# Degree products in three row groups, and a neighbour mask computed from the running count

## The diff under test

The three degree products of a block read their 6 weight and 6 data rows from partitions 0, 32 and 64, each its own copy. For that `WB` is built on 70 partitions, and `degl` is loaded by three DMAs of 6 rows and no longer two of 3 rows. `same` is loaded for blocks 0 and 1 only; for each later block VectorE makes it from `deg_rep` (running count above 1), behind the subtraction, in the step of the block two before it.

```diff
--- before.py
+++ after.py
@@ -17,6 +17,8 @@
 AHEAD = 5
 MORE = 3
 FIRST = 1
+GROUPS = 3
+BR = (GROUPS - 1) * 32 + 6
 SKIP = float(1 << 20)
 EPS = 1e-5
 ROUND = float(3 << 22)
@@ -96,14 +98,14 @@
         zz = sb("zz", [P, SLOTS])
         dd = sb("dd", [P, SLOTS])
         same = [sb(f"same{k}", [P, SLOTS], BF16) for k in range(2)]
-        degl = [sb(f"degl{k}", [6, SLOTS], BF16) for k in range(3)]
+        degl = [sb(f"degl{k}", [GROUPS * 32, SLOTS], BF16) for k in range(3)]
         deg_rep = [sb(f"deg_rep{k}", [P, SLOTS], U16) for k in range(2)]
         rows = [sb(f"rows{k}", [P, SLOTS]) for k in range(2)]
         lnbuf = [sb(f"lnbuf{k}", [P, SUB, P]) for k in range(LN_RING)]
         WA = [sb(f"WA{t}", [P, 3 * P]) for t in range(2)]
         WD = [sb(f"WD{t}", [P, 3 * P]) for t in range(2)]
         WH = [sb(f"WH{t}", [P, 3 * P]) for t in range(2)]
-        WB = [sb(f"WB{t}", [6, 3 * P], BF16) for t in range(2)]
+        WB = [sb(f"WB{t}", [BR, 3 * P], BF16) for t in range(2)]
         bias = [sb(f"bias{t}", [P, 4]) for t in range(2)]
         idw = sb("idw", [P, 2 * P])
         ident = idw[:, 1:P + 1]
@@ -154,7 +156,7 @@
         wih_sb = [over_h1(3 * 2 * P).rearrange("p (g f) -> p g f", g=3) for _ in range(2)]
         whh_sb = [over_h1(3 * P).rearrange("p (g f) -> p g f", g=3) for _ in range(2)]
         wihT = [over_h1(2 * 3 * P).rearrange("p (c g) -> p c g", c=2) for _ in range(2)]
-        bm_rep = [over_h1(2 * 6).rearrange("p (c r) -> p c r", c=2) for _ in range(2)]
+        bm_rep = [over_h1(2 * BR).rearrange("p (c r) -> p c r", c=2) for _ in range(2)]
         bias_f = over_h1(3 * P)
         part = [over_h1(3 * P // 2, BF16) for _ in range(3)]
         rest = [over_h1(3 * P) for _ in range(2)]
@@ -212,6 +214,7 @@
         src_turned = sem("src_turned")
         dst_turned = sem("dst_turned")
         scan_a = sem("scan_a")
+        same_made = sem("same_made")
         scanned = sem("scanned")
         hT_ready = sem("hT_ready")
         r_done = sem("r_done")
@@ -259,6 +262,9 @@
         def tcol(t):
             return slice(t * P, (t + 1) * P)
 
+        def group(i):
+            return slice(32 * i, 32 * i + 6)
+
         def sub_rows(ap, s):
             a = s * P * SUB
             return ap[a:min(N, a + P * SUB), :].rearrange("(p r) f -> p r f", r=SUB)
@@ -308,18 +314,17 @@
             in_row(raw_src[FULL - P:FULL - P + 1, P:P + REM], src[FULL * P:E])
 
             def same_load(g):
-                b, k = g % NB, g % 2
-                if g >= 2:
-                    sp.wait_ge(scan_a, g - 1)
+                b, k = g, g
                 sp.dma_start(same[k][:, :], rows_d[0:1, cols(b)].broadcast_to([P, SLOTS])).then_inc(same_in[k], 16)
 
             def degl_load(g):
                 b, d = g % NB, g % 3
                 if g >= 3:
                     sp.wait_ge(z_done, g - 2)
-                for r in (1, 2):
-                    sp.dma_start(degl[d][3 * (r - 1):3 * r, :],
-                                 rows_d[r:r + 1, cols(b)].broadcast_to([3, SLOTS])).then_inc(degl_in[d], 16)
+                for i in range(GROUPS):
+                    sp.dma_start(degl[d][32 * i:32 * i + 6, :],
+                                 bass.AP(rows_d.tensor, EP + b * SLOTS, [[EP, 2], [0, 3], [1, SLOTS]]))\
+                      .then_inc(degl_in[d], 16)
 
             def deg_load(g):
                 b, k = g % NB, g % 2
@@ -328,7 +333,6 @@
                 sp.dma_start(deg_rep[k][:, :], deg_d[:, cols(b)].broadcast_to([P, SLOTS])).then_inc(deg_in[k], 16)
 
             def row_load(g):
-                same_load(g)
                 deg_load(g)
                 degl_load(g)
 
@@ -517,7 +521,7 @@
 
             def mult_bias(t, to):
                 for c in range(2):
-                    last = nc.tensor.matmul(to[0:6, 0:3 * P], bm_rep[t][:, c, :], wihT[t][:, c, :],
+                    last = nc.tensor.matmul(to[0:BR, 0:3 * P], bm_rep[t][:, c, :], wihT[t][:, c, :],
                                             start=(c == 0), stop=(c == 1))
                 last.then_inc(w_mult, 1)
 
@@ -583,16 +587,16 @@
                 nc.tensor.matmul(psR[:, :], WA[t][:, r_], aT[v][:, :], start=False, stop=False)
                 pe.wait_ge(scanned, g + 1)
                 nc.tensor.matmul(psR[:, :], WD[t][:, r_], dhT[v][:, :], start=False, stop=False)
-                pe.wait_ge(degl_in[d], (g // 3 + 1) * 32)
+                pe.wait_ge(degl_in[d], (g // 3 + 1) * 16 * GROUPS)
                 if b == 0:
                     pe.wait_ge(w_ready, t + 1)
-                nc.tensor.matmul(psR[:, :], WB[t][:, r_], degl[d][:, :], start=False, stop=True).then_inc(r_done, 1)
+                nc.tensor.matmul(psR[:, :], WB[t][group(0), r_], degl[d][group(0), :], start=False, stop=True).then_inc(r_done, 1)
                 if g >= 1:
                     pe.wait_ge(npre_done, g)
-                nc.tensor.matmul(psI[:, :], WB[t][:, n_], degl[d][:, :], start=True, stop=False)
+                nc.tensor.matmul(psI[:, :], WB[t][group(1), n_], degl[d][group(1), :], start=True, stop=False)
                 if g >= 1:
                     pe.wait_ge(z_ready, g)
-                nc.tensor.matmul(psZ[:, :], WB[t][:, z_], degl[d][:, :], start=True, stop=False)
+                nc.tensor.matmul(psZ[:, :], WB[t][group(2), z_], degl[d][group(2), :], start=True, stop=False)
                 if g >= 1:
                     pe.wait_ge(rh_done, g)
                 nc.tensor.matmul(psN[:, :], WH[t][:, 2 * P:3 * P], h, start=True, stop=True).then_inc(n_done, 1)
@@ -862,6 +866,7 @@
             nc.vector.memset(raw_dst[0:1, 0, 0:1], -1).then_inc(pads_set, 1)
             nc.vector.memset(ones_f, 1.0)
             nc.vector.memset(carry[0:1, 0:1], 0.0)
+            nc.vector.memset(sel[0:BR, :], 0.0)
             for a in (f_src, f_dst, near[:, 1, :]):
                 nc.vector.memset(a, 0.0)
             for c in range(2):
@@ -902,7 +907,7 @@
             for t in range(2):
                 for c in range(2):
                     last = nc.vector.tensor_copy(bm_rep[t][:, c, :],
-                                                 bcol[:, 2 * t + c:2 * t + c + 1].broadcast_to([P, 6]))
+                                                 bcol[:, 2 * t + c:2 * t + c + 1].broadcast_to([P, BR]))
             last.then_inc(bm_ready, 1)
             for c in range(2):
                 nc.vector.tensor_scalar(f_head[:, tcol(c)], f_dst[:, tcol(c)], near[:, c, 0:1], None,
@@ -938,7 +943,10 @@
             link(nc.vector.tensor_copy(b_hi, f_deg))
             nc.vector.tensor_tensor(b_lo, f_deg, b_hi, ALU.subtract).then_inc(deg_ready, 1)
             dve.wait_ge(consts, 2)
-            link(nc.vector.tensor_tensor(sel[0:6, 0:3], ident[0:6, 0:3], ident[0:6, 3:6], ALU.add))
+            for i in range(GROUPS):
+                one = ident[group(i), 32 * i:32 * i + 6]
+                last = nc.vector.tensor_tensor(sel[group(i), 0:3], one[:, 0:3], one[:, 3:6], ALU.add)
+            link(last)
 
             def gate_bias(t):
                 i, h = 4 + 3 * t, 10 + 3 * t
@@ -948,27 +956,30 @@
 
             def bias_rows(t, n):
                 if t == 1:
-                    take(bias_f[0:6, :], psV[0:6, 0:3 * P], n)
+                    take(bias_f[0:BR, :], psV[0:BR, 0:3 * P], n)
                 dve.wait_ge(w_taken, n)
                 rem = bias_f
                 for k in range(3):
-                    link(nc.vector.tensor_copy(part[k][0:6, :], rem[0:6, :]))
+                    link(nc.vector.tensor_copy(part[k][0:BR, :], rem[0:BR, :]))
                     if k < 2:
-                        link(nc.vector.tensor_tensor(rest[k][0:6, :], rem[0:6, :], part[k][0:6, :], ALU.subtract))
+                        link(nc.vector.tensor_tensor(rest[k][0:BR, :], rem[0:BR, :], part[k][0:BR, :], ALU.subtract))
                         rem = rest[k]
-                link(nc.vector.tensor_scalar(pick[0][0:6, :], part[0][0:6, :], sel[0:6, 0:1], None, ALU.mult))
-                link(nc.vector.scalar_tensor_tensor(out=pick[1][0:6, :], in0=part[1][0:6, :], scalar=sel[0:6, 1:2],
-                                                    in1=pick[0][0:6, :], op0=ALU.mult, op1=ALU.add))
-                return nc.vector.scalar_tensor_tensor(out=WB[t][:, :], in0=part[2][0:6, :], scalar=sel[0:6, 2:3],
-                                                      in1=pick[1][0:6, :], op0=ALU.mult, op1=ALU.add)
-
-            take(bias_f[0:6, :], psR[0:6, 0:3 * P], 3)
+                link(nc.vector.tensor_scalar(pick[0][0:BR, :], part[0][0:BR, :], sel[0:BR, 0:1], None, ALU.mult))
+                link(nc.vector.scalar_tensor_tensor(out=pick[1][0:BR, :], in0=part[1][0:BR, :], scalar=sel[0:BR, 1:2],
+                                                    in1=pick[0][0:BR, :], op0=ALU.mult, op1=ALU.add))
+                return nc.vector.scalar_tensor_tensor(out=WB[t][:, :], in0=part[2][0:BR, :], scalar=sel[0:BR, 2:3],
```

(17 more changed lines are left out.)

## The computation

```python
deg = segment_sum(ones(E), dst, n_nodes)
has_msg = (deg > 0)[:, None]
for t in range(2):
    m = concat([h[src], h[dst]], -1) @ W_msg[t].T + b_msg[t]
    agg = segment_sum(m, dst, n_nodes)
    gi = agg @ W_ih[t].T + b_ih[t]
    gh = h @ W_hh[t].T + b_hh[t]
    r = sigmoid(ir + hr); z = sigmoid(iz + hz)
    n = tanh(inn + r * hn)
    h = where(has_msg, (1 - z) * n + z * h, h)
out = layernorm(x + h)      # x: [100000, 128], fp32
```

## Baseline

| What | Value |
|---|---|
| Median of 3 runs | 1114.9 us |
| The profiled execution | 1111.45 us, span 1109.7 us, granted clock 0.974 |
| TensorE busy | 1037.3 us, 93% |
| VectorE busy | 866.7 us, 78% |
| ScalarE busy | 763.0 us, 69% |
| GpSimd busy | 790.9 us, 71%, about 0.30 us of issue before each instruction comes on top |
| 200 to 500 us | TensorE 293.9 us, ScalarE 272.1 us, VectorE 248.8 us, DMA share 0.96 to 0.97 |
| Round one's last gather issued | 519.20 us |
| Round two's first gather | 573.88 us, after a wait of 53.7 us for the store of round one's last rows |
| GpSimd's waits | 53.7 us there, 13.8 us for the layer norm's last stores, else hardly any |
| Landing of layer-norm stores and loads, 200 to 500 us | median 7.0 and 7.6 us from issue |
| Degree products, 98 of each | 387, 377 and 379 ns modelled, 6 rows by 128 columns, 512 elements |
| TensorE waits for the sigmoid z, 200 to 500 us | 5.6 us, 7 times |

### Profiler output for the unedited kernel

How to read it: one execution, slowest core, us unless ns; L and a number is a source line. 1 busy time by engine, 2 the same in 40 slices (tenths; PEclk the granted TensorE clock), 3 DMA queues, 4 the chain that set the end, 5 groups by cost and what they waited for, 6 DMA issues and landing times.

```text
span 1109.7 us, 15479 instructions
## 1 busy us (share of the span) xinstructions
PE 1037.3 (93%) x3895; PEld 503.4 (45%) x3895; DVE 866.7 (78%) x2172; ACT 763.0 (69%) x1904; POOL 790.9 (71%) x791
## 2 busy tenths in 40 slices
PE   4899999999999999999959899999999999999990
PEld 2444454445454454544424444444544454454440
DVE  4889988888878888788847887777877877878862
ACT  1396887999988999889957765555556555554331
POOL 6777777777777777775027377777777777777775
PEclk9899999999999999999979999999999999999995
DMA  6799899999999999999867544344334434333310
GB/s 208 240 313 362 286 311 340 314 375 347 318 341 320 362 348 337 323 331 349 294 225 226 168 125 114 115 128 120 116 119 122 116 118 126 117 112 100 104 53 30
DMA packets 125229, 246.04 MB, mean 222 GB/s; under 512 B 25742, under 2 KB 62521, under 8 KB 125140
## 3 DMA queue, kind: packets, MB, share of 16 engines
q1 hardware_dynamic: 96820, 193.47, 50.7%
q0 software_dynamic: 25088, 49.87, 15.3%
q10 hardware_dynamic: 3232, 1.72, 0.6%
HBM read 143.64 MB, written 102.88 MB: 222 GB/s over the span
## 4 chain that ended last, share of the span: by engine, by line
PE 50%; ACT 20%; DVE 18%; issue 7%; DMA 3%; POOL 1%; SPq 1%; ACTq 0%; DVEq 0%; POOLq 0%
ACT lnbuf L771 11%; PE psN L598 5%; DVE st L881 4%; PE psI L599 4%; PE psI L600 4%; PE psR L581 4%; PE psR L583 4%; PE psZ L603 4%; PE psR L585 4%; PE psZ L605 4%; PE psZ L604 4%; PE psV L633 2%; PE psS L558 2%; ACT psV L793 2%; PE psH L619 2%
## 5 line engine op out<-in xcount | busy, mean ns | idle before, releaser
L771 ACT ACTIVATE lnbuf<-lnbuf,small 128x128 f32<-128x128 f32 (+1 forms) x784 | 321.7, 488 | 13.8 <-DVE small L1038 13.7
L445 POOL DMA_INDIRECT srcbuf<-h_rows,pos x196 | 193.1, 985 | 113.2 <-DMA h_rows<-rows 53.7
L477 POOL DMA_INDIRECT out_rows<-h,idx x196 | 201.1, 1026 | 75.6 <-issue 52.5
L445 POOL DMA_INDIRECT dstbuf<-in_x,idx x192 | 194.8, 1015 | 58.5 <-issue 57.0
L445 POOL DMA_INDIRECT srcbuf<-in_x,idx x192 | 192.5, 1003 | 60.0 <-issue 57.0
L757 ACT ACTIVATE rn<-rn,bias 128x512 f32<-128x512 f32 x98 | 70.7, 722 | 127.6 <-DVE rn L1001 127.2
L881 DVE BATCH_NORM_STATS2 st<-lnbuf 128x6 f32<-128x256 f32 x392 | 148.1, 419 | 1.9 <-DMA lnbuf<-in_x 1.8
L745 ACT ACTIVATE rn<-psR,bias 128x512 f32<-128x512 f32 x98 | 66.7, 681 | 93.4 <-PE psR L589 78.1
L977 DVE TENSOR_TENSOR_SCAN aT<-same,aT,psS 128x512 f32<-128x512 bf16 x96 | 122.1, 1272 | 1.8 <-PE psS L558 1.8
L752 ACT ACTIVATE zz<-psZ,bias 128x512 f32<-128x512 f32 x98 | 66.5, 679 | 69.1 <-PE psZ L605 69.1
L1015 DVE TENSOR_TENSOR dd<-zz,dd 128x512 f32<-128x512 f32 x98 | 67.4, 688 | 55.0 <-ACT zz L752 54.9
(11 more groups left out here) (189 smaller groups left out, 1827.2 us busy)
## 6 DMA issues: line engine op xcount, KB each, us to landing
lnbuf<-in_x SPq DMA_DIRECT2D x97, 512.0 KB, 7.4
out_rows<-lnbuf SPq DMA_DIRECT2D x97, 512.0 KB, 6.6
same<-rows_d SPq DMA_DIRECT2D x98, 128.0 KB
deg_rep<-deg_d SPq DMA_DIRECT2D x98, 128.0 KB
h_rows<-srcbuf SPq DMA_DIRECT2D x49, 256.0 KB
xd_spill<-dstbuf SPq DMA_DIRECT2D x49, 256.0 KB, 5.2
h_rows<-rows SPq DMA_DIRECT2D x49, 256.0 KB
dstbuf<-xd_spill SPq DMA_DIRECT2D x49, 256.0 KB, 2.7
```

The costliest lines, as they stand in the source:

```text
L445: nc.gpsimd.indirect_dma_start(out=buf[:, tcol(t)], out_offset=None, in_=rows_of, in_offset=bass.IndirectOffsetOnAxis(ap=index(t), axis=0) ...
L477: nc.gpsimd.indirect_dma_start(out=out, out_offset=bass.IndirectOffsetOnAxis(ap=idx[:, 2, c:c + 1], axis=0), in_=h1[:, tcol(c)], in_offset ...
L771: last = nc.scalar.activation(lnbuf[s % LN_RING][0:n, r, :], lnbuf[s % LN_RING][0:n, r, :], ACT.Identity, bias=small[v][0:n, 4, c:c + 1], ...
```

## Timing with the edit

Run time went up by 1.2%.

The changed kernel took 1129.44 us (median of 4 runs, 1127.98 to 1130.72) against 1115.53 us of the kernel before (4 runs, 1113.62 to 1116.94): ratio 1.0125, 95% interval 1.0105 to 1.0146. It is slower. The profiled executions have spans of 1127.6 and 1109.7 us, 17.9 us apart. The medians are 13.9 us apart: the profiled execution of the kernel before, 1111.45 us, was faster than each of its four timed runs, so differences to its trace come out some 4 us too large.

The account below looks back on a forecast made before the run. The prediction took GpSimd to set the end of the second round and counted TensorE's gain only in the first: 1114.9 - 11 (TensorE) + 3 (late update) + 2 (GpSimd held up) = 1109 us, range 1098 to 1119.

Parts of the forecast that it names:

- What TensorE saves in round two is worth nothing: Second round: GpSimd, busy or issuing for 149.7 of 150 us, sets the end, so TensorE's saving there is mostly worthless.
- The mask may hold up GpSimd, 2 us: Second round: making the mask on VectorE may delay GpSimd a little, 2 us lost.
- the 0.2 to 0.6 us allowed: VectorE, each block: estimated time to make the mask, mostly while it waits for the sigmoid.
- In round one TensorE's gain counts, 11 us: First round: overlapping degree products save 0.44 us a block, at most 22 us; half counted because of sigmoid waits.
- The 3 us for late square roots: VectorE's mask delays the update where VectorE also has the square roots: 3 us lost.
- VectorE waits 1 us a block for the running count, 1125 us: Most first-round blocks: the mask waits for its degree row, delaying the update; some 20 us net added, 1125 us.
- The side: The whole kernel: the outcome slower, given a chance of 0.20.

## Looking back

### Why the prediction was wrong

The prediction said 1109 us, faster; the kernel went from 1115.53 to 1129.44 us. It summed 11 us won and 3 lost in round one and 2 us lost in round two. In the traces round one lost 7.4 us and round two 10.5. By medians, which are steadier than single traces, the kernel with the groups in round one alone (mask loaded, three loads) is 5.5 us slower than before (1119.80 against 1114.28 us) and the changed kernel, with them in both rounds and the mask on VectorE, another 9.6. Point by point.

**The main cause.** In the second round GpSimd sets the pace, with eight indirect transfers to start a block, and one that begins while VectorE runs an instruction with two SBUF tensor inputs takes longer by nearly all that is left of that instruction. How many begin so depends on how VectorE's instructions lie against GpSimd's starts. The row groups shorten TensorE's block from 10.25 to 9.82 us, VectorE's instructions move against GpSimd's starts, and more of them meet: the excess of GpSimd's second-round instructions over their undisturbed length (945 ns a gather, 985 ns a scatter) rose in sum from 15.9 to 28.6 us, and the second round from 528.3 to 538.8 us. 71 starts of the kernel before fell under such an instruction, with 11.6 of its 15.9 us; in the changed kernel 117 did, with 25.2 of its 28.6 us. With the three products back in one row group in the second round alone, it took 528.9 us; with the row groups there alone, 538.9 us. With two of VectorE's four such instructions given an input in PSUM in the second round, it took 530.4 us, and the kernel 1119.00 us. The direction was not to be read from the block's length: with the update gate's product moved behind others, at 10.33 us a block, the excess was 37.4 us, and with the mask on VectorE and the products as before, at the 10.25 us of before, 25.0 us. Nothing in the kernel before secures that it met so few. The timeline of the changed kernel shows single meetings (GpSimd and VectorE alone: start us, us):

```profile
731.58 0.68 DVE L1206 TENSOR_TENSOR h<-psH,dstbuf 128x512 f32<-128x512 f32 x1
...
732.03 1.00 POOL L481 DMA_INDIRECT out_rows<-h,idx  x1 [0.30 <-issue]
...
732.98 0.68 DVE L1025 TENSOR_TENSOR dd<-h,rn 128x512 f32<-128x512 f32 x1
733.33 1.17 POOL L481 DMA_INDIRECT out_rows<-h,idx  x1 [0.30 <-issue]
733.57 0.28 DVE L996 TENSOR_SCALAR same<-deg_rep 128x512 bf16<-128x512 uint16 x1
734.71 0.69 DVE L1032 TENSOR_TENSOR dd<-zz,dd 128x512 f32<-128x512 f32 x1 [0.86 <-ACT zz L756]
734.81 1.45 POOL L481 DMA_INDIRECT out_rows<-h,idx  x1 [0.30 <-issue]
```

The scatter of 732.03 begins under a sum with one PSUM input and takes 1.00 us. That of 733.33 begins with 0.33 us left of a subtraction of two SBUF tensors and takes 1.17. That of 734.81 begins with 0.59 us left of a product of two and takes 1.45. The longer the rest, the longer the start. Over both rounds of eight traces (all kernels but the two with loads issued last), by how much of the VectorE instruction is left when GpSimd's begins, to the nearest 0.1 us:

| Two SBUF inputs, left to run | 0.1 us | 0.2 | 0.3 | 0.4 | 0.5 | 0.6 |
|---|---|---|---|---|---|---|
| GpSimd instructions | 341 | 170 | 143 | 190 | 189 | 232 |
| mean excess, us | 0.01 | 0.08 | 0.18 | 0.27 | 0.37 | 0.48 |

Of 582 that began under a VectorE instruction of the same size with one PSUM input none was over 0.1 us longer, and the mean was 0.006 us. The Trainium skill, "SBUF — State Buffer", section "Who interferes with whom", says that a VectorE instruction with two SBUF inputs contends with a GpSimd instruction that reads SBUF, and one with at most one SBUF input outside the two-port modes does not; the traces agree, 0.48 us against 0.006 us.

**"What TensorE saves in round two is worth nothing."** The prediction read that GpSimd sets the second round, and that was right. The step that failed is that an engine off the limit was taken to be free to speed up, and GpSimd's time to stay as it was but for 2 us. TensorE's shorter block moved the instructions of VectorE against GpSimd's starts, and that limit grew: 10.5 us.

**"The mask may hold up GpSimd, 2 us."** The mechanism exists, but it is small, and what the mask cost came another way. The mask takes VectorE 300 ns, inside the 0.2 to 0.6 us allowed. In four of the eight traces it is there, and 40 of GpSimd's instructions began with 0.15 to 0.25 us of it left: they were 0.07 us longer on average, as those are (0.08 us) that begin with as much left of an instruction with two SBUF inputs. But few meet it: in the second round of the changed kernel 8 starts, with 0.5 us in all. Where the mask began inside a GpSimd instruction that no VectorE instruction with two SBUF inputs met at its start, some 125 times, the excess was 0.01 us on average. The larger price came with a shift of the other instructions: with the mask alone the kernel took 1122.29 us, ratio 1.0073, and the excess was 25.0 us at blocks of 10.25 us, 19.5 us of it under the count product and the update's instructions. That the mask moved them is inferred from these rows. The same page of the Trainium skill says that an instruction in a two-port mode, which `tensor_scalar` can enter, locks GpSimd out for its whole length. The starts under the mask agree with it; the price is small because the mask is short and seldom met.

**"In round one TensorE's gain counts, 11 us."** The block is 0.43 us shorter where nothing waits, as forecast, and after six blocks the changed kernel led by 2.8 us. Then it lost more than it won: its first gather of round two came at 581.26 us, 7.4 us late in the two traces. Two things that the prediction named or left out are seen. It waits more for the sigmoid z, 23.4 us up to 565 us where the kernel before waited 10.1 us, and the clock falls more often. Timeline and windows of the changed kernel (us, busy us of TensorE, its weight loads, VectorE, ScalarE, GpSimd, granted clock, DMA share, GB/s):

```profile
112.94 0.60 PE L599 MATMUL psZ<-degl,WB 6*128 6x512 bf16 x1 [2.48 <-ACT zz L756]
113.47 2.08 PE L602 MATMUL psN<-hT,WH 128*128 128x512 f32 x2
```

```profile
100.00:112.50 12.50, 9.35 (x35) 4.59 (x33) 11.90 (x30) 5.94 (x15) 9.88 (x9) 1.00 0.93 332
112.50:119.30 6.80, 6.36 (x8) 2.62 (x9) 6.35 (x26) 6.50 (x16) 5.16 (x6) 0.50 0.64 176
```

Within an idle time of 2.48 us the granted clock falls to 0.50 and stays there for 6.8 us (1.2 GHz and not 2.4), and the pair of matmuls that took 1.12 us takes 2.08. From 100 to 560 us the changed kernel spends 20.4 us at half clock and the kernel before 10.2 us. The difference is at most 5.1 us of TensorE's work lost. The Trainium skill, "TensorE: Matmul & The Clock Gate", part "The HAM clock gate", says that idle time takes the engine back to half its clock; the trace agrees. The length of one wait does not tell whether it falls. In the kernel before it falls at 246.0 us, 1.2 us after the end of a wait of only 1.05 us, and in the changed kernel it stays at 1.00 behind a wait of 2.18 us. The rows, of the kernel before and of the changed one:

```profile
244.77 0.38 PE L595 MATMUL psZ<-degl,WB 6*128 6x512 bf16 x1 [1.05 <-ACT zz L752]
246.00:249.40 3.40, 3.40 (x5) 1.35 (x4) 3.40 (x7) 3.40 (x8) 2.79 (x3) 0.50 1.01 386
```

```profile
212.70 0.38 PE L599 MATMUL psZ<-degl,WB 6*128 6x512 bf16 x1 [2.18 <-ACT zz L756]
212.70:216.00 3.30, 3.30 (x8) 1.53 (x9) 2.99 (x13) 2.99 (x8) 2.69 (x3) 1.00 1.02 407
```

What the prediction put at nothing is the third load of degree rows. The degree rows came in two loads that take SyncE 274 ns each to issue (median) and now come in three of 587 ns, 1.76 us a block and no longer 0.55. Two records, of the kernel before and the changed one (duration min/median/max in ns):

```profile
L321 SPq DMA_DIRECT2D degl<-rows_d x196: 252/274/668, 25.1 to 1055.5; - x196
```

```profile
L325 SPq DMA_DIRECT2D degl<-rows_d x294: 581/587/1227, 25.3 to 1064.3; - x147
```

With the three loads, the mask loaded as before and all products of round one in one row group, the first gather came at 583.10 us, 9.2 us late: the loads, with what is set up for them, cost round one more than TensorE's faster blocks give back (581.11 us with both, a difference of 2.0 us that is no clearer than that of two equal rounds, 3.0 us). VectorE waited 9.6 us for the layer norm's loads there, where it waited 1.8 us before. In the changed kernel SyncE has the mask's load off its hands, and that wait was 5.0 us; the mask on VectorE may take its place as a cost (with the mask alone the first gather came at 578.66 us). The 3 us for late square roots can only be bounded: ScalarE's wait for them in round one grew from 11.8 to 15.8 us. How the 7.4 us divide between loads, mask and clock was not settled: issuing the loads later gave back 2.1 us in one kernel and lost 7.4 us in the other.

**"VectorE waits 1 us a block for the running count, 1125 us."** The side was right, the cause was not: this wait was 0.6 us in all of round one. The sum did not come out either: 20 us on top of 1109 are 1129 us, and that this is nearly the measured time is chance.

### What to carry to other kernels

Before shortening an engine that shares the pace with another, ask what moves when its block gets shorter: here VectorE's instructions slid against GpSimd's starts, and a saving of 0.43 us a block on TensorE cost 10 us on GpSimd. Test such a change in each stage by itself, and compare single traces only with their spread in mind: two equal first rounds ended 3 us apart. Where GpSimd issues indirect transfers without a pause, give VectorE's tensor-tensor instructions one input in PSUM if a bank is free, and price GpSimd's start by what VectorE runs at that moment, not by a mean. Count the issue time on the queue engine of every load that a layout change adds, by its own access pattern, not by its bytes.

### What the hardware showed that was not expected

- An indirect DMA instruction of GpSimd asks for something that VectorE holds only at its beginning: one that begins with 0.6 us left of a VectorE instruction with two SBUF inputs is 0.48 us longer, and one that has begun 0.1 us or more before VectorE's product with the count is longer by 0.01 us at most on average.
- Where both begin within 0.05 us it can go the other way: in 27 cases VectorE's instruction, begun first, took 0.72 to 0.77 us and not its 0.67 to 0.69, and GpSimd's was at most 0.04 us longer. In 152 others with at least 0.65 us left by the record, GpSimd's was 0.53 us longer.
- Where the VectorE instruction writes does not matter, only what it reads: of the instructions that began under the subtraction of two SBUF tensors into PSUM, 23 were 8.5 us longer in sum; of those under the product of an SBUF and a PSUM tensor into PSUM, 30 were 0.3 us longer.
- Three matmuls of 6 rows in three row groups and three banks start within 0.01 us of each other and together take TensorE 0.32 us; one row group after the other takes 0.75 us. The Trainium skill, "TensorE: Matmul & The Clock Gate", part "Packing small matmuls", has them run at the same time with starts about 4 ns apart; the trace agrees with it to its 0.01 us.
- A load of 6 rows with one access pattern over two rows repeated three times takes SyncE 587 ns to issue (median), one of 3 rows from a single row 274 ns.
